# A multi-layer kernel on eight cores: the adds, subtracts and casts of the attention exponents' chain on GpSimd

**Profile.** One profiled execution on the slowest core, in us unless ns is written; L12 is line 12 of the kernel. 1 busy time (PEld: TensorE's weight loads), 2 busy tenths in 40 slices (PEclk: granted clock), 3 DMA queues, 4 the chain that ended last, 5 costly groups with the idle time before them and its releaser, 6 DMA issues. The chain is left out here.

```text
span 4026.2 us, 65591 instructions; the slowest of 8 cores (3968.4 to 4026.2 us)
## 1 busy us (share of the span) xinstructions
PE 3267.5 (81%) x22884; PEld 2136.9 (53%) x22884; DVE 2243.9 (56%) x3299; ACT 1867.7 (46%) x2286; POOL 779.7 (19%) x797
## 2 busy tenths in 40 slices
PE   5788776877967978888878878888878888888986
PEld 3335554655533436665555555556555555566652
DVE  4442111111156536777888778878777778871116
ACT  2201111111112115556767767777767767775540
POOL 2001221222111002222122212211111111112212
PEclk9899888889998989999999999999999999999988
DMA  7162687665265553674434463144645544448329
GB/s 176 43 148 94 131 151 144 138 132 117 91 176 200 116 146 79 144 141 101 101 72 106 92 127 80 40 98 108 131 100 129 119 101 104 102 108 168 94 89 342
DMA packets 185132, 491.08 MB, mean 122 GB/s; under 512 B 79623, under 2 KB 92583, under 8 KB 160240
## 3 DMA queue, kind: packets, MB, share of 16 engines
q0 software_dynamic: 94208, 264.28, 36.1%
q1 hardware_dynamic: 90608, 222.62, 16.2%
HBM read 1249.74 MB, written 134.74 MB: 344 GB/s over the span
## 5 line engine op out<-in xcount | busy, mean ns | idle before, releaser
L1616 PE MATMUL psum<-l_xgt,wA 128*128 128x256 bf16 x5888 | 773.4, 279 | 149.6 <-ACT hraw L1663 61.8
L1616 PEld LDWEIGHTS psum<-l_xgt,wA 128*128 128x128 bf16 x5888 | 577.3, 100 | 382.5 <-issue 221.2
L1628 PE MATMUL psum<-wA,l_h 128*128 128x256 bf16 x5888 | 720.1, 277 | 72.6 <-ACT hraw L1663 54.7
L1642 ACT ACTIVATE es<-psum,rn 128x1024 f32<-128x1024 f32 x512 | 571.7, 1117 | 439.6 <-DVE rn L1711 424.0
L137 POOL DMA_INDIRECT wA<-l1w,wrow x368 | 374.3, 1017 | 1909.5 <-PE psum L1616 1275.3
L1708 DVE TENSOR_REDUCE mx<-psum 128x16 f32<-128x1024 f32 x512 | 625.3, 1221 | 156.4 <-PE psum L1568 138.8
L1628 PEld LDWEIGHTS psum<-wA,l_h 128*128 128x128 bf16 x5888 | 578.1, 99 | 236.6 <-issue 121.2
L1717 DVE TENSOR_REDUCE sg<-es 128x16 f32<-128x1024 f32 x512 | 624.3, 1219 | 30.9 <-ACT es L1642 28.9
L1656 ACT ACTIVATE pt<-psum 128x1024 bf16<-128x1024 f32 x512 | 523.4, 1022 | 103.4 <-PE psum L1584 101.0
L1663 ACT ACTIVATE hraw<-psum,l_b 128x256 f32<-128x256 f32 x736 | 336.6, 477 | 185.5 <-PE psum L1616 179.9
L1584 PE MATMUL psum<-qa,ka 128*128 128x512 bf16 x1024 | 313.2, 388 | 86.4 <-ACT es L1642 79.9
(11 more groups left out here) (262 smaller groups left out, 3034.0 us busy)
## 6 DMA issues: line engine op xcount, KB each, us to landing
s_y<-e_y SPq DMA_DIRECT2D x46, 512.0 KB
s_yp<-l_y SPq DMA_DIRECT2D x46, 512.0 KB
l_y<-s_yp SPq DMA_DIRECT2D x46, 512.0 KB
s_y<-l_y SPq DMA_DIRECT2D x46, 512.0 KB
wA<-shared POOLq DMA_DIRECT2D x12, 1024.0 KB
s_xgt<-l_xgt SPq DMA_DIRECT2D x23, 512.0 KB
l_xgt<-s_xgt SPq DMA_DIRECT2D x23, 512.0 KB
n_xr<-x SPq DMA_DIRECT2D x16, 512.0 KB, 5.0
```

What stands on the lines that cost most here:

```text
L1616: mm = t.matmul(slot(place[st]), wA[:, w0:w0 + 128], xgt[vis % 2][:, k * 256:(k + 1) * 256], start=(k == 0), stop=(k == KT - 1))
L1628: mm = t.matmul(slot(place[st]), h[vis % 2][:, fm * 256 + tl * 128:fm * 256 + (tl + 1) * 128], wA[:, w0:w0 + 256], start=(fm == 0), stop=( ...
L1642: s.activation(es[n % 2][:], unit(place[("s",) + st[1:]]), AF.Exp, bias=rn[:, n % 4:n % 4 + 1]).then_inc(es_done, 1)
```

**Starting point.**

- time, median of 3 runs: 4014.87 us (4010.76 to 4025.72)
- the profiled execution: 4027.97 us
- its span, slowest core (3): 4026.2 us
- spans of the eight cores: 3968.4 to 4026.2 us
- mean granted TensorE clock, core 3: 0.939
- TensorE busy: 3267.5 us, 81%
- VectorE busy: 2243.9 us, 56%
- ScalarE busy: 1867.7 us, 46%
- GpSimd busy: 779.7 us, 19%

**Computes.**

```python
def step(carry, kv):
    o, m, l = carry
    kj, vj = kv
    s = jnp.einsum('bhnqd,bhkd->bhnqk', qb, kj) * scale
    m_new = jnp.maximum(m, s.max(axis=-1))
    p = jnp.exp(s - m_new[..., None])
    alpha = jnp.exp(m - m_new)
    l_new = alpha * l + p.sum(axis=-1)
    o_new = (alpha[..., None] * o + jnp.einsum('bhnqk,bhkd->bhnqd', p, vj)) / l_new[..., None]
    return ((o_new, m_new, l_new), None)
...
x = L0_attn_x
xn = _layernorm(x, axis=-1)
x = x + ssm(xn) + moe0(xn)
xn = _layernorm(x, axis=-1)
x = x + attention(xn) + moe1(xn)
```

**Modification.** The chain's steps `c2` and `c4` go from VectorE's program to GpSimd's, with the add and the subtract that stood behind the third scan in `c3`; the scans, the clamp and the small subtract in `c0` stay on VectorE. Two semaphores join the engines, `ch_c` ahead of the third scan and `ch_s` behind it, and `c0` waits for the chain of the head before. In the order of the beats `c2`, `c3` and `c4` move from 3, 5 and 7 to 2, 4 and 5.

```diff
         LEAD = 11
         NVIS = 2 * NT
-        CHAIN = {0: "c0", 1: "c1", 3: "c2", 5: "c3", 7: "c4"}
+        CHAIN = {0: "c0", 1: "c1", 2: "c2", 4: "c3", 5: "c4"}
 
         def woven_order():
             stat = [(u, par, qt, h) for u in range(NPAIR) for par in range(2) for qt in range(NTT) for h in range(2)]
@@ -1370,6 +1371,8 @@
                 ch_a = sem("w_cha")
                 ch_l = sem("w_chl")
                 ch_n = sem("w_chn")
+                ch_c = sem("w_chc")
+                ch_s = sem("w_chs")
                 beta = sem("w_beta")
                 bt = sem("w_bt")
                 p_done = sem("w_p")
@@ -1442,9 +1445,38 @@
                         gather(g, xg[tl][:], d_xn1, tok_i[1][:, tl:tl + 1], last_t).then_inc(xg_in, 16)
                     g.wait_ge(const, 1)
                     gather(g, b1t[0][:], d_b1, brow_i[:, 0:1], last_b).then_inc(b1_ld[0], 16)
+                    def seg(ts, c0, n, step=1):
+                        return bass.AP(ts, c0, [[NQ, 128], [NBLK, NTT], [step, n]])
+
                     for st in order:
                         kind = st[0]
-                        if kind == "U" and st[2] % 4 == 3 and st[1] + 1 < NVIS:
+                        if kind == "c2":
+                            g.wait_ge(ch_n, 2 * st[1] + st[2] + 1)
+                            g.tensor_tensor(cl[:].rearrange("p (r b) -> p r b", b=16), cl[:].rearrange("p (r b) -> p r b", b=16),
+                                            bass.AP(cm, 15, [[NQ, 128], [16, NQ // 16], [0, 16]]), ALU.add)
+                            g.drain()
+                            g.tensor_tensor(cd[:, 1:NQ], cm[:, 0:NQ - 1], cl[:, 1:NQ], ALU.subtract)
+                            g.drain()
+                            g.memset(seg(cd, 0, 1), 0.0)
+                            g.drain().then_inc(ch_c, 1)
+                        elif kind == "c4":
+                            u, par = st[1:]
+                            off = 0 if par else 64
+                            hi = bass.AP(bturn, off, [[NTT * 128, 128], [128, NTT], [1, NBLK]])
+                            lo = bass.AP(bturn, off + 32, [[NTT * 128, 128], [128, NTT], [1, NBLK]])
+                            g.wait_ge(ch_s, 2 * u + par + 1)
+                            if u:
+                                g.wait_ge(t_mm, u)
+                            g.tensor_tensor(cl[:], cl[:], cm[:], ALU.add)
+                            g.drain()
+                            g.tensor_tensor(seg(cd, 0, NBLK), bass.AP(cm, NBLK - 1, [[NQ, 128], [NBLK, NTT], [0, NBLK]]),
+                                            seg(cl, 0, NBLK), ALU.subtract)
+                            g.drain()
+                            g.tensor_copy(hi, seg(cd, 0, NBLK))
+                            g.drain()
+                            g.tensor_tensor(lo, seg(cd, 0, NBLK), hi, ALU.subtract)
+                            g.drain().then_inc(beta, 1)
+                        elif kind == "U" and st[2] % 4 == 3 and st[1] + 1 < NVIS:
                             vis, fm = st[1:]
                             nv = vis + 1
                             g.wait_ge(up_mm, 16 * vis + fm + 1)
@@ -1718,6 +1750,9 @@
                                             es[n % 2][:].rearrange("p (b k) -> p b k", k=64), axis=AX.X, op=ALU.add
                                             ).then_inc(es_free, 1)
                         elif kind == "c0":
+                            hd = 2 * st[1] + st[2]
+                            if hd:
+                                v.wait_ge(beta, hd)
                             v.drain()
                             v.tensor_tensor_scan(cm[:], negm[:], mx[:], 0.0, ALU.add, ALU.max)
                             v.drain()
@@ -1729,31 +1764,9 @@
                             v.tensor_tensor_scan(cl[:], alph[:], sg[:], 0.0, ALU.mult, ALU.add)
                             v.drain()
                             v.tensor_scalar(cl[:], cl[:], TINY, None, ALU.max).then_inc(ch_l, 1)
-                        elif kind == "c2":
-                            v.wait_ge(ch_n, 2 * st[1] + st[2] + 1)
-                            v.tensor_tensor(cl[:].rearrange("p (r b) -> p r b", b=16), cl[:].rearrange("p (r b) -> p r b", b=16),
-                                            bass.AP(cm, 15, [[NQ, 128], [16, NQ // 16], [0, 16]]), ALU.add)
-                            v.drain()
-                            v.tensor_sub(cd[:, 1:NQ], cm[:, 0:NQ - 1], cl[:, 1:NQ])
-                            v.drain()
-                            v.memset(seg(cd, 0, 1), 0.0)
                         elif kind == "c3":
-                            v.drain()
-                            v.tensor_tensor_scan(cm[:], keepb[:], cd[:], 0.0, ALU.mult, ALU.add)
-                            v.drain()
-                            v.tensor_add(cl[:], cl[:], cm[:])
-                            v.drain()
-                            v.tensor_tensor(seg(cd, 0, NBLK), bass.AP(cm, NBLK - 1, [[NQ, 128], [NBLK, NTT], [0, NBLK]]),
-                                            seg(cl, 0, NBLK), ALU.subtract)
-                        elif kind == "c4":
-                            off = 0 if st[2] else 64
-                            hi = bass.AP(bturn, off, [[NTT * 128, 128], [128, NTT], [1, NBLK]])
-                            lo = bass.AP(bturn, off + 32, [[NTT * 128, 128], [128, NTT], [1, NBLK]])
-                            v.drain()
-                            v.tensor_copy(hi, seg(cd, 0, NBLK))
-                            v.drain()
-                            v.tensor_tensor(lo, seg(cd, 0, NBLK), hi, ALU.subtract)
-                            v.drain().then_inc(beta, 1)
+                            v.wait_ge(ch_c, 2 * st[1] + st[2] + 1)
+                            v.tensor_tensor_scan(cm[:], keepb[:], cd[:], 0.0, ALU.mult, ALU.add).then_inc(ch_s, 1)
                         elif kind == "turn":
                             u = st[1]
                             v.wait_ge(t_mm, u + 1)
```

**Predicted.** VectorE was taken to set TensorE's pace in the sixteen chains, costing 35 us; taking 4 of 8.3 us a chain off VectorE gains 35 x 4 / 8.3, or 17 us, giving 3998 us, range 3974 to 4024.

**After the run.** Run time went down by 0.67%.

| | before | after |
|---|---|---|
| time, median of 4 runs each | 4015.85 us | 3990.05 us (3986.09 to 3994.45) |
| ratio, with 95% interval | | 0.9933 (0.9910 to 0.9957) |
| the profiled execution, slowest core | 4027.97 us, core 3 | 3994.45 us, core 4 |
| mean span of the eight cores | 3992.4 us | 3966.9 us |
| from the first row maximum of head 1 to the last of head 15, mean of the cores | 1957.0 us | 1925.7 us |

The kernel is faster by 26 us, 0.67% by the ratio.

The account below looks back on a forecast made before the run.

Parts of the forecast that it names:

- The mechanism: In the woven order, TensorE waits for PSUM held by ScalarE's exponentials, which stood idle 424 us for VectorE's row maxima.
- its main term: In the sixteen chains: each costs TensorE about 2.2 us, 35 us in all.
- a loss that had been put at nothing: GpSimd's moved steps: about 3 us ahead of the third scan and 5 us after it, taken as fitting GpSimd's room.
- what a chain costs TensorE, 2.2 us: TensorE busy 32.28 us in 40 from a chain's start, 34.46 midway between chains; about 2.2 us lost a chain.
- The step that scaled it: TensorE's 35 us loss shrinks in proportion as VectorE's chain goes from 8.3 to 4.3 us: 35 x 4 / 8.3, 17 us.
- the other side: VectorE reaches the third scan before GpSimd is through, losing up to 3 us sixteen times, 48 us; slower by over 0.5%: 12%.
- the way to 4046 us: At the third scan, VectorE loses all 3 us sixteen times: 48 us, less the 17 gained, makes 4046 us.
- the 1.25 us of the row that the prediction used: On GpSimd, a 128x512 float32 operation took 1.25 us in the profile before; it priced the moved steps.

**Why the prediction was right, and which term it mis-sized.**

The prediction gave 3998 us, between 3974 and 4024, for a gain of 17 us; the kernel took 3990.05 us against 4015.85, a gain of 26 us with an interval of about 17 to 36. A gain of over 0.5%, which came, had been given 40%, less than the 48% for a time within 0.5%. The mechanism was the forecast one; the size of its main term was not, and that the time still came within 8 us of the forecast was partly luck, since a loss that had been put at nothing offset a part of the error.

**The main cause.** Sixteen times, VectorE's chain of three scans and some smaller operations stood in a woven order, laid out in beats (32 to an attention head), in which TensorE waits for PSUM, ScalarE's exponentials hold it, and these wait for VectorE's row maxima. The change takes about 4 us of it off VectorE each time. With the moved operations left out on every engine the kernel took 3966.21 us, ratio 0.9879. With VectorE given 4.8 us of other work at the same beats, while GpSimd still did the chain's arithmetic, the stretch from the first row maximum of head 1 to the last of head 15 (the fifteen heads below; 1957.0 us before and 1925.7 after, mean of eight cores) went from 1921.6 to 1980.5 us on cores 4 to 7, above the 1952.9 of before on them. With the earlier beats alone the kernel kept its time, ratio 1.0001, and with the work moved at the old beats one execution took 3986.03 us. So the gain is the relief of VectorE, not the schedule, and it falls in the first twelve beats of a head (52.0 to 49.7 us); the other twenty took 78.8 and then 79.0.

**The term that failed: what a chain costs TensorE, 2.2 us.** The prediction compared TensorE's busy time in 40 us from each chain's start with 40 us midway between chains, 32.28 against 34.46 us, and took the difference for the loss. With the whole chain off VectorE the kernel took 3927.75 us, ratio 0.9779, and the fifteen heads fell by 6.0 us each. (That run also takes away ScalarE's waits for VectorE inside the chain, 3.7 us a chain, so the 6.0 us are the price of the chain and not of VectorE's 8.3 us of work alone.)

Three things hid that. First, the stretches were not at the chain's starts. They stood an even 131.2 us apart from 1642 us on (such stretches give exactly these means), while the chains started at 1643.9, 1791.1, 1923.6, 2049.8 us and so on, up to 20 us later than the stretch. Laid from the sixteen true starts on the same core, the sum is:

```profile
sum 640.00, PE 501.14 PEld 339.43 DVE 518.43 ACT 404.57 POOL 113.38; mean PE 31.32 PEld 21.21 DVE 32.40 ACT 25.29 POOL 7.09
```

That is 3.1 us under the 34.46 midway, and would have made the forecast gain 24 us, near the measured 26, though the price would still have been half the measured one. Second, a chain's eleven beats lasted 50.5 us (757.3 over fifteen), so 40 us did not hold them. Third, busy time is not work: for the same matmuls TensorE was busy 596 us with the chain and 570 without. The granted clock averaged 0.95 in those stretches with the chain and 0.97 without. The share of TensorE's busy time that the lower clock took, an estimate from the granted clock within that time, was 36 us and 16 us, which is about 20 of the 26 us; the rest is open. The timeline before shows such a place. The columns are the stretch, its length, the busy time of TensorE, its weight loads, VectorE, ScalarE and GpSimd, the granted clock and the DMA:

```profile
1922.00:1926.00 4.00, 4.00 (x32) 2.36 (x29) 2.72 (x5) 1.90 (x3) 0.00 (x0) 1.00 0.82 168
1926.00:1928.90 2.90, 0.29 (x2) 0.00 (x0) 2.38 (x5) 1.88 (x2) 0.00 (x0) 0.91 0.01 3
1928.90:1933.60 4.70, 4.65 (x28) 3.23 (x29) 4.02 (x5) 1.98 (x5) 0.99 (x1) 0.69 0.17 16
```

TensorE idles 2.7 us, and in the 4.7 us behind it the granted clock is 0.69 of 2.4 GHz on average, which only a part of them at the 1.2 GHz level gives. Two groups of eight matmuls of the same line and shape, one ahead of the idle time and one right behind it (start, duration in us):

```profile
1924.82 1.04 PE L1616 MATMUL psum<-l_xgt,wA 128*128 128x256 bf16 x8
...
1928.95 1.87 PE L1616 MATMUL psum<-l_xgt,wA 128*128 128x256 bf16 x8 [2.66 <-DVE osum L1768]
```

1.04 and 1.87 us. A stall costs its idle time and then slower matmuls that count as busy, so a comparison of busy shares leaves this part out.

**The step that scaled it.** The prediction scaled the chain's cost by VectorE's work, 4 of 8.3 us. That held roughly: 6.0 x 4 / 8.3 is 2.9 us a head, and leaving the moved part out on every engine was worth 2.6 us. The scans and the rest that stayed were worth 3.5 us for 4.3 us of work, with ScalarE's waits for them. With the right cost of a chain the sum would have been 16 x 2.9, 46 us, less what GpSimd's side gives back, in place of 17.

**What was left out of the sum, and named as the other side.** The prediction priced GpSimd's part at 3 us ahead of the third scan and took it for free, with VectorE waiting there as the way to 4046 us. VectorE did wait, but in three to five of the sixteen chains, for 6.7 to 17.6 us on a core. Against the kernel without the moved part, the changed one took 7.4 us more in the fifteen heads, where two kernels of equal time (before, and before with the earlier beats) differed by 3.8, and 21 us more in the mean span of the cores. The long waits have a cause that the prediction didn't see, the `drain` that GpSimd's program has between its first two operations, ahead of the operation that needs the first one's result. A chain on core 4 after, GpSimd's timeline (start, duration, idle time ahead):

```profile
2665.15 0.99 POOL L137 DMA_INDIRECT wA<-l1w,wrow  x1 [3.38 <-PE psum L1660]
2666.17 1.11 POOL L1455 TENSOR_TENSOR cl<-cl,cm 128x512 f32<-128x512 f32 x1
2676.45 1.09 POOL L1458 TENSOR_TENSOR cd<-cm,cl 128x511 f32<-128x511 f32 x1 [9.17 <-issue]
2677.67 0.13 POOL L1460 MEMSET cd<- 128x16 f32 x1
```

The add took 1.11 us and the subtract began 9.2 us after its end. VectorE at the same time:

```profile
2670.51 0.41 DVE L1809 COPY l_y<-psum 128x256 f32<-128x256 f32 x1
2677.97 1.22 DVE L1769 TENSOR_TENSOR_SCAN cm<-keepb,cd 128x512 f32<-128x512 bf16 x1 [7.04 <-POOLq L1461]
```

It stood 7.04 us. That this handover is the give-back in the fifteen heads is likely and not shown. The three cores whose VectorE waited longest (15.9 to 17.6 us) took 9 to 23 us more than without the moved part, the other five 0 to 6 us. With the step ahead of the third scan back on VectorE, the fifteen heads took 1927.9 us, 2 us more than the changed kernel, but cores 0 to 3 and cores 4 to 7 moved in opposite ways by more than that. What makes up the rest of the 21 us stays open.

**What held.** TensorE waited for no weights and not for the chain's result, which it transposes, so the gathers that stand behind the chain's steps in GpSimd's order cost nothing that its waits show. GpSimd's adds were 1.1 to 1.3 us long, near the 1.25 us of the row that the prediction used. VectorE's remaining work was not slowed: the row maximum took 1222 ns (1221 before), the sum 1220 (1219), the scan 1217 (1225).

**What to carry to other kernels.**

To price work on an engine that feeds the busiest one, compare stretches that hold the same work of the busiest engine, or leave the work out once, and don't read the price from busy shares in stretches of equal length: here they gave 2.2 us, and 3.1 with the stretches in the right places, where it was 6.0. Lay stretches from the starts that the trace has; a fixed spacing was up to 20 us off. A burst on a feeding engine can cost nearly its own length, here 0.65 us for a us (4 us left out) and 0.82 us for a us (4.8 us put in, a part of it slowed by GpSimd), though the engine is busy only 55% of the span. Work moved to GpSimd goes well where nobody needs it soon; a step whose result VectorE needs within two beats earned nothing that these runs can tell from noise.

**What the runs showed of the hardware.**

- A drain on GpSimd can be long when an indirect DMA has just been issued. The drains behind the chain's first operation took 1.3 to 12.4 us on core 4, median 5.4, counted with the 1.1 us of that operation. On cores 0 and 1, in the one chain on each where the last gather instruction had ended over 8 us before the first operation, the next one followed it after 0.3 us; where one had ended within 0.1 us of it, after 0.4 to 9.8 us, and where one had ended 1.5 us before, after 11.1 and 12.2 us. What exactly the drain waits for no run here shows.
- VectorE and GpSimd did not slow each other while VectorE's instruction was a reduction with one input, 1.22 us with GpSimd's arithmetic beside it or not. A clamp from SBUF to SBUF, 0.43 us alone, took 2.12 us where GpSimd's gather instruction (1.00 us) was already running when it began and GpSimd's add (1.28 us) followed the gather at once; it ended 0.3 us after that add. Eleven clamps on cores 4 to 7 met this order, the gather 0.5 to 0.8 us ahead of them, and took 1.84 to 2.12 us; eleven others, where a gather began 0.1 to 0.3 us behind the clamp's start, took 0.43 us. The Trainium skill, in "SBUF — State Buffer", section "Who interferes with whom", has it that VectorE's two-port modes, and its instructions with two SBUF inputs against GpSimd's reads, share a port pair with GpSimd under an exclusive lock, which goes to the one that starts first. The trace agrees: the clamp was held up where GpSimd had begun first and not where it had begun first itself. That the moved adds did not collide in the changed kernel fits as well: what VectorE does beside them are reductions and PSUM reads.
- Around 2.7 us without a matmul TensorE's granted clock fell: it was 1.00 ahead of them, 0.91 over the 2.9 us that hold them and 0.69 on average over the next 4.7 us, and eight matmuls of 128x256 took 1.87 us in place of 1.04.
